# Context in both orders from the host, rotation of the last unit in front of the input's low part, high-part products of both halves first

## The diff under test

The host lays the context out in four forms, as it is and with its halves exchanged, each in both orders (position by feature and feature by position), once for either half of the partitions; the tables come in both orders too. One load of 512 KB a tile replaces two of 64 KB. VectorE rotates both orders in three operations of 512 elements in place of five of 128 or 256. The turning of the context on TensorE and its copy on ScalarE are gone, and with them the block-diagonal buffer and the memset that zeroed it. VectorE rotates unit 11 before it makes the low part of the next tile's input. Unit 0 does the eight products with the input's high part, of both halves, before the four with its low part.

```diff
-                    sp.dma_start(kv_in[0:DC], kv_tiles[t]).then_inc(kv_loaded, 16)
-                    sp.dma_start(kv_in[DC:P], kv_tiles[t]).then_inc(kv_loaded, 16)
+                    sp.dma_start(kv_in[:], ctx_kv[t]).then_inc(kv_loaded, 16)
...
-            pool.memset(kv_bd[:], 0.0).then_inc(zeroed, 1)
...
-                copy_kvt(t)
...
             def kv_rope(t):
-                dve.wait_ge(kv_loaded, 32 * t + 32)
-                c = cosk[:].unsqueeze(1).broadcast_to([P, TB, DC])
-                dve.tensor_tensor(kvc[:], kv_in[:], c, ALU.mult).then_inc(kv_scaled, 1)
-                half = DC // 2
-                for a in range(2):
-                    mine, other = slice(a * half, a * half + half), slice((1 - a) * half, (1 - a) * half + half)
-                    dve.tensor_tensor(kvs[:, :, mine], kv_in[:, :, other],
-                                      sink[:, mine].unsqueeze(1).broadcast_to([P, TB, half]),
+                dve.wait_ge(kv_loaded, 16 * t + 16)
+                for part, (out, table) in enumerate(((kvc, cosk), (kvs, sink))):
+                    dve.tensor_tensor(out[:], kv_in[:, part], table[:].unsqueeze(2).broadcast_to([P, 2, TB, DC]),
                                       ALU.mult).then_inc(kv_scaled, 1)
...
-                for e in range(2):
-                    rows = slice(DC * e, DC * e + DC)
-                    dve.tensor_tensor(kv_bd[rows, :, DC * e:DC * e + DC], kvc[rows], kvs[rows],
-                                      ALU.add).then_inc(kv_rotated, 1)
+                dve.tensor_tensor(kv[:], kvc[:], kvs[:], ALU.add).then_inc(kv_rotated, 1)
...
+                    rope(t, n)
                     if n == 11 and more:
                         split_xt(t + 1)
-                    rope(t, n)
...
-                for half in range(2):
-                    steps = [(k, ws, xs) for xs, ws in THREE for k in range(KX)]
-                    for i, (k, ws, xs) in enumerate(steps):
-                        if n == 0 and half == 0 and i == len(steps) - KX:
-                            pe.wait_ge(xt_ready, t + 1)
...
+                steps = [(half, k, ws, xs) for half in range(2) for xs, ws in THREE for k in range(KX)]
+                if n == 0:
+                    steps.sort(key=lambda step: step[3] == LO)
+                high, whole = 2 * KX, 3 * KX
+                for i, (half, k, ws, xs) in enumerate(steps):
+                    if n == 0 and i == 2 * high:
+                        pe.wait_ge(xt_ready, t + 1)
...
-            def turn_kv(t):
-                pe.wait_ge(kv_rotated, 2 * t + 2)
-                if peeled(t, 0):
-                    pe.wait_ge(n_ready, 3)
-                for b in range(TB):
-                    mm = pe.transpose(kv_bank[:, b * P:(b + 1) * P], kv_bd[:, b, :], ident[:])
-                mm.then_inc(kvt_turned, 1)
...
-                                               kvt_bd[rows, b, rows], start=True, stop=True)
+                                               kv[rows, 1, b, :], start=True, stop=True)
...
-                                           kv_bd[rows, b, rows], prob_t[rows, b % 2, quarter * TILE:(quarter + 1) * TILE],
+                                           kv[rows, 0, b, :], prob_t[rows, b % 2, quarter * TILE:(quarter + 1) * TILE],
...
-                turn_kv(t)
```

More of the change, by code:

```diff
@@ L75, in block_kernel @@
     out_tiles = out.rearrange("(t s p) c -> t s p c", s=SUBS, p=P)
-    kv_tiles = ctx_kv.rearrange("(t b) l d -> t l b d", b=TB)
     with ExitStack() as stack:
@@ L105, in block_kernel @@
         ropeq = sb("ropeq", [P, 2, 2, 2, S])
-        cosk = sb("cosk", [P, DC])
-        sink = sb("sink", [P, DC])
+        cosk = sb("cosk", [P, 2, DC])
+        sink = sb("sink", [P, 2, DC])
         ident = sb("ident", [P, P])
@@ L125, in block_kernel @@
         latent = sb("latent", [P, TB, PAIRS, S])
[L126 to L130, removed]
+        kv_in = sb("kv_in", [P, 2, 2, TB, DC])
+        kvc = sb("kvc", [P, 2, TB, DC])
+        kvs = sb("kvs", [P, 2, TB, DC])
+        kv = sb("kv", [P, 2, TB, DC])
         stage = ExitStack()
@@ L175, in block_kernel @@
         d_bank = [bank[0], bank[4]]
-        x2_bank, x_bank, kv_bank = [bank[1]], bank[2], bank[3]
+        x2_bank, x_bank = [bank[1]], bank[2]
         f_last = {NT - 2: [q_ps[0], bank[1], lat_ps, bank[1], lat_ps, bank[1]],
@@ L247, in block_kernel @@
         kv_rotated = sem("kv_rotated")
-        kvt_turned = sem("kvt_turned")
-        kvt_ready = sem("kvt_ready")
         sc_begun = sem("sc_begun")
@@ L390, in body @@
                     if not peeled(t, 0):
-                        sp.wait_ge(kv_rotated, 2 * t)
-                    sp.dma_start(kv_in[0:DC], kv_tiles[t]).then_inc(kv_loaded, 16)
-                    sp.dma_start(kv_in[DC:P], kv_tiles[t]).then_inc(kv_loaded, 16)
+                        sp.wait_ge(kv_rotated, t)
+                    sp.dma_start(kv_in[:], ctx_kv[t]).then_inc(kv_loaded, 16)
                 if more:
@@ L537, in copy_latent @@
                 last.then_inc(lat_ready, 1)
[L539 to L542, removed]
             def exp(u, b, groups=range(2 * BLK)):
@@ L658, in check_ffn @@
                 if i == 0:
-                    act.wait_ge(zeroed, 3)
+                    act.wait_ge(zeroed, 2)
                 act.activation(src.bitcast(F32), w[:, LO].bitcast(F32), ACT.Square,
@@ L838, in kv_rope @@
             def kv_rope(t):
-                dve.wait_ge(kv_loaded, 32 * t + 32)
-                c = cosk[:].unsqueeze(1).broadcast_to([P, TB, DC])
-                dve.tensor_tensor(kvc[:], kv_in[:], c, ALU.mult).then_inc(kv_scaled, 1)
-                half = DC // 2
-                for a in range(2):
-                    mine, other = slice(a * half, a * half + half), slice((1 - a) * half, (1 - a) * half + half)
-                    dve.tensor_tensor(kvs[:, :, mine], kv_in[:, :, other],
-                                      sink[:, mine].unsqueeze(1).broadcast_to([P, TB, half]),
+                dve.wait_ge(kv_loaded, 16 * t + 16)
+                for part, (out, table) in enumerate(((kvc, cosk), (kvs, sink))):
+                    dve.tensor_tensor(out[:], kv_in[:, part], table[:].unsqueeze(2).broadcast_to([P, 2, TB, DC]),
                                       ALU.mult).then_inc(kv_scaled, 1)
-                dve.wait_ge(kv_scaled, 3 * t + 3)
-                if peeled(t, 0):
-                    dve.wait_ge(zeroed, 2)
-                else:
+                dve.wait_ge(kv_scaled, 2 * t + 2)
+                if not peeled(t, 0):
                     dve.wait_ge(ctx_done, SUBS * t)
-                for e in range(2):
-                    rows = slice(DC * e, DC * e + DC)
-                    dve.tensor_tensor(kv_bd[rows, :, DC * e:DC * e + DC], kvc[rows], kvs[rows],
-                                      ALU.add).then_inc(kv_rotated, 1)
+                dve.tensor_tensor(kv[:], kvc[:], kvs[:], ALU.add).then_inc(kv_rotated, 1)
             def groups(ap):
@@ L1147, in q_unit @@
                     pe.wait_ge(lat_ready, GROUPS * t + n // QC)
-                for half in range(2):
-                    steps = [(k, ws, xs) for xs, ws in THREE for k in range(KX)]
-                    for i, (k, ws, xs) in enumerate(steps):
-                        if n == 0 and half == 0 and i == len(steps) - KX:
-                            pe.wait_ge(xt_ready, t + 1)
-                        mm = pe.matmul(q_ps[n % 2][:, half * TILE:(half + 1) * TILE], a_w[:, ws, k, g, kind, half, :],
-                                       xt[:, xs, k, :], start=(i == 0), stop=(i == len(steps) - 1))
+                steps = [(half, k, ws, xs) for half in range(2) for xs, ws in THREE for k in range(KX)]
[5 more added lines that the diff above has]
+                        pe.wait_ge(xt_ready, t + 1)
+                    first = i == 0 if n == 0 else i % whole == 0
+                    last = i >= 2 * whole - 1 or i == 2 * high + KX - 1 if n == 0 else i % whole == whole - 1
+                    mm = pe.matmul(q_ps[n % 2][:, half * TILE:(half + 1) * TILE], a_w[:, ws, k, g, kind, half, :],
+                                   xt[:, xs, k, :], start=first, stop=last, skip_group_check=(n == 0))
                 mm.then_inc(q_ready, 1)
@@ L1178, in to_latent @@
                 mm.then_inc(lat_done, 1)
-            def turn_kv(t):
-                pe.wait_ge(kv_rotated, 2 * t + 2)
-                if peeled(t, 0):
-                    pe.wait_ge(n_ready, 3)
-                for b in range(TB):
-                    mm = pe.transpose(kv_bank[:, b * P:(b + 1) * P], kv_bd[:, b, :], ident[:])
-                mm.then_inc(kvt_turned, 1)
             def scores(u, half, ending, last=False):
                 if half == 0:
-                    pe.wait_ge(kvt_ready, u + 1)
+                    pe.wait_ge(kv_rotated, u + 1)
+                    if peeled(u, 0):
+                        pe.wait_ge(n_ready, 3)
                     pe.wait_ge(lat_ready, GROUPS * u + GROUPS)
@@ L1458 @@
```

(10 more changed lines are left out.)

## The computation

```python
# 32 sequences of 64 positions, 256 wide; context of 64 x 64 for each sequence
q = layernorm(x) @ Wq.T                      # 16 heads of 128
q_big = rope(einsum(q, w_kc_q))              # 192 a head
kv_r = kv_c * cos + rotate_half(kv_c) * sin  # the context, rotated
scores = (q_big @ W_qr) . (kv_r @ W_kr)      # 64 x 64 for each head, no scaling
ctx_c = softmax(scores) @ kv_r               # back on the 64-wide context
x = x + (ctx_c @ w_kc_kv.T) @ Wo.T
x = x + down(silu(gate(ln)) * up(ln)), ln = layernorm(x)   # integer weights with scales
```

## Where the time went without the edit

| what | value |
|---|---|
| median of three runs | 410.47 us (409.66 to 413.21) |
| the profiled execution | 409.68 us, span 407.9 us |
| TensorE busy | 389.2 us (95%) |
| VectorE busy | 295.7 us (73%) |
| ScalarE busy | 205.7 us (50%) |
| GpSimd busy | 223.0 us (55%) |
| chain that ended last, by engine | PE 83%, DVE 8%, ACT 4% |
| context turned, TensorE, L1185 | 4.8 us |
| turned context copied, ScalarE, L541 | 4.7 us |
| context rotated, VectorE, L841, L845 and L855 | 3.8, 6.6 and 6.7 us |

### Profiler output for the unedited kernel

How to read it: one execution, slowest core, us unless ns; L and a number is a source line. 1 busy time by engine, 2 the same in 40 slices (tenths; PEclk the granted TensorE clock), 3 DMA queues, 4 the chain that set the end, 5 groups by cost and what they waited for, 6 DMA issues and landing times.

```text
span 407.9 us, 12206 instructions
## 1 busy us (share of the span) xinstructions
PE 389.2 (95%) x4549; PEld 347.1 (85%) x4549; DVE 295.7 (73%) x661; ACT 205.7 (50%) x781; POOL 223.0 (55%) x224
## 2 busy tenths in 40 slices
PE   7899988999999999999999999999999999996995
PEld 7788767888989899898989988998989998975784
DVE  2569966686778867787778687787778677857664
ACT  2349639403871268413961367324950387128523
POOL 1239657433874558435864568435854487342434
PEclk9999999999999999999999999999999999997899
DMA  8996032112110030002200031003100121010000
GB/s 282 328 303 210 9 88 56 27 28 64 44 34 17 24 109 26 26 26 81 60 26 23 29 90 32 19 26 96 45 26 26 51 57 27 24 44 25 2 28 29
DMA packets 33087, 26.21 MB, mean 64 GB/s; under 512 B 11040, under 2 KB 32416, under 8 KB 33056
## 3 DMA queue, kind: packets, MB, share of 16 engines
q1 hardware_dynamic: 26912, 20.46, 17.6%
q10 hardware_dynamic: 6144, 5.32, 4.5%
HBM read 15.28 MB, written 2.10 MB: 43 GB/s over the span
## 4 chain that ended last, share of the span: by engine, by line
PE 83%; DVE 8%; ACT 4%; issue 3%; POOL 2%; POOLq 0%; ACTq 0%; DVEq 0%
PE banks L1153 30%; PE banks L1245 11%; PE banks L1176 10%; PE banks L1276 9%; PE banks L1291 4%; PE banks L1236 4%; PE banks L1223 4%; PE banks L1209 3%; PE banks L1095 3%; ACT prob L552 2%; POOL q_long L448 1%; PE banks L1402 1%; DVE qsin L835 1%; DVE rowmax L863 1%; DVE kvs L845 1%
## 5 line engine op out<-in xcount | busy, mean ns | idle before, releaser
L1153 PE MATMUL banks<-xt,a_w 128*128 128x256 f32 x1152 | 157.9, 286 | 2.1 <-DVE a_w L944 1.2
L1153 PEld LDWEIGHTS banks<-xt,a_w 128*128 128x128 f32 x1152 | 142.6, 189 | 6.9 <-issue 3.0
L448 POOL TENSOR_TENSOR q_long<-q_long,qsin 128x512 f32<-128x512 f32 x64 | 83.1, 1299 | 94.9 <-DVE qsin L835 94.6
L552 ACT ACTIVATE prob<-banks,rowmax 128x64 f32<-128x64 f32 x224 | 67.8, 363 | 22.4 <-DVE rowmax L863 22.4
L835 DVE TENSOR_TENSOR qsin<-banks,ropeq 128x512 f32<-128x512 f32 x96 | 65.3, 680 | 0.0
L535 ACT ACTIVATE latent<-banks 128x512 f32<-128x512 f32 (+1 forms) x39 | 19.7, 526 | 86.2 <-PE banks L1176 85.8
L834 DVE TENSOR_TENSOR q_long<-banks,ropeq 128x512 f32<-128x512 f32 x64 | 43.9, 686 | 23.4 <-PE banks L1153 23.0
L552 ACT ACTIVATION_READ_ACCUMULATOR prob<-banks,rowmax 128x1 f32 x224 | 56.2, 258 | 0.0
L448 POOL TENSOR_TENSOR q_mixed<-q_mixed,qsin 128x512 f32<-128x512 f32 x32 | 41.0, 1280 | 27.5 <-DVE qsin L835 27.4
L1276 PE MATMUL banks<-x2t,gu_w 128*128 128x256 f32 x352 | 52.2, 291 | 1.2 <-ACT x2t L586 0.7
L1276 PEld LDWEIGHTS banks<-x2t,gu_w 128*128 128x128 f32 x352 | 45.4, 191 | 7.0 <-issue 5.0
(11 more groups left out here) (94 smaller groups left out, 528.6 us busy)
## 6 DMA issues: line engine op xcount, KB each, us to landing
q_short<-q_mixed SPq DMA_DIRECT2D x64, 64.0 KB, 2.0
q_short<-q_mixed SPq DMA_DIRECT2D x128, 32.0 KB, 1.9
xn<-in_x SPq DMA_DIRECT2D x8, 256.0 KB, 3.0
wq_in<-in_wq SPq DMA_DIRECT2D x8, 256.0 KB, 6.8
wq_in<-in_wo_t ACTq DMA_DIRECT2D x4, 512.0 KB, 5.3
xres<-in_x SPq DMA_DIRECT2D x8, 256.0 KB, 2.8
out_y<-y SPq DMA_DIRECT2D x16, 128.0 KB, 1.7
wkcq_in<-in_w_kc_q SPq DMA_DIRECT2D x8, 192.0 KB, 6.6
```

The lines of the kernel that those rows point to most:

```text
L448: pool.tensor_tensor(q, q, qsin[:, n % 2, :], ALU.add).then_inc(q_summed, 1)
L552: last = act.activation(prob[:, b, cols], s_bank[2 * (b // 2) + g % 2][:, at:at + S], ACT.Exp, bias=rowmax[:, b, g:g + 1], accum_out=rowsu ...
L1153: mm = pe.matmul(q_ps[n % 2][:, half * TILE:(half + 1) * TILE], a_w[:, ws, k, g, kind, half, :], xt[:, xs, k, :], start=(i == 0), stop=(i ...
```

## Forecast, written ahead of the run

TensorE was taken to set the time in steady tiles. Gains of 3.0, 0.7, 0.4 and 0.3 us sum to 4.4 us, less 0.4 us for VectorE; from 409.7 to 410.5 us this gave 405.9 us, range 404.2 to 408.4.

## Measured

New time over old: 0.994, so faster.

| kernel | median of its executions | against before (95% interval) |
|---|---|---|
| before | 411.80 us (20 executions, 409.66 to 413.67) | 1 |
| the change | 409.26 us (20 executions, 407.77 to 410.70) | 0.994 (0.9924 to 0.9955) |

The change is 2.5 us faster, 0.6%, and not the 4.0 us of the forecast; 409.26 us lies above its range. The forecast counted from 409.7 to 410.5 us, of three executions; the twenty have a median of 411.80 us.

What follows compares the result with a forecast made beforehand.

Steps and rivals of the forecast that it cites:

- The start: Start of the kernel: one memset less before the identity may give 0.3 us.
- strongest way to miss: VectorE slows more, each end waits 0.6 us for the low part, context load delays weights 1 us: 410.5 us.
- The transposes: Four context transposes on TensorE go: 0.6 us a tile, 4.8 us over eight; five steady ends give 3.0 us.
- the earlier unit 0: Steady tile ends: unit 0 begins 0.6 us earlier, asks for the low part at 318.6; ready near 318.5.
- Behind tile 0: End of tile 0: transposes were free there; rotating unit 11 first brings its sum forward 0.7 us.
- Behind tile 1: End of tile 1: less cover for the earlier start, given 0.4 us.
- Behind tile 7: End of tile 7: the sum of unit 11 is the next wait, so no gain.
- VectorE's rotation of the context: Three 128x512 operations take 2.1 to 2.9 us; possible low-part lateness of about 0.2 us an end, 0.4 us taken off.

## Looking back

### Why the prediction was wrong

The measured outcome, 2.5 us faster, is made of a gain of 0.44 us at every end of a tile from tile 2 on and a loss of about 1 to 2 us at the start. With tile 0's context load moved behind the feed-forward weights, the kernel was 4.3 to 4.6 us faster than before (406.4 and 407.7 us, six executions each). So the gain comes from the removed transposes and the reorder together, and most of what was missing went to that load.

409.26 us lies 3.4 us above the 405.9 us of the forecast. The gain accounts for 1.5 us of that: 4.0 us were expected and 2.5 measured. The other 1.9 us are the starting point, 409.7 to 410.5 us from three executions (4.0 us less is 405.7 to 406.5 us), where twenty have a median of 411.80 us. From the forecast's own starting point a gain of 2.5 us would have ended inside its range, so that the time lies outside it is in part the chance of those three executions.

- The start. The forecast took a gain of 0.3 us there, from a memset less in front of the identity. It put the larger context load at nothing in its sum and named it only in its strongest way to miss, at 1 us. This step failed. The identity was ready 0.33 us earlier (TensorE's first product at 1.54 against 1.87 us), and unit 0's order removed a wait of 0.39 us for the first input's low part. But that lead, 0.84 us by unit 5, ended at unit 6, which needs a folded weight whose high part ScalarE copies. ScalarE's issue of the first Wo load stood in front of that copy, lasted 4.22 us (2.47 before) and ended at 28.97 us (28.06 before). TensorE waited 1.5 us, and tile 1's input was turned 0.95 us later than before. The list of waits before the change did not show this, since TensorE came to that weight just in time. With the load moved behind the feed-forward weights the issue ended at 27.7 us, and tile 1's input was turned 0.3 to 0.4 us earlier than before. The load's price alone is less sure: 384 KB more at the start of the kernel before made it 0.6 us slower, with an interval from 0.3 us faster to 1.6 us slower.
- The transposes were put at 0.60 us a tile, from the sum of their busy time. This term was mis-sized: from start to start they held TensorE's queue 0.43 us, and a tile went from 44.88 to 44.43 us (mean from tile 3 to tile 7). Over the four tiles that this mean spans and one more end it is 2.2 us in place of 3.0.
- That the earlier unit 0 would just find its input's low part, behind the rotation of unit 11 and its own eight high products, held: there was no wait for it in these tiles. What the forecast did not say is that in these tiles the removal alone is worth next to nothing. With the context in both orders but the old order of rotation and of unit 0, a tile stayed at 44.85 us and the kernel took 412.4 us. With the reorder alone (rotation of unit 11 first, unit 0's high products first) and the transposes kept, the tile stayed at 44.87 us and the kernel took 410.3 us. With the context in both orders and the rotation first, but unit 0 half by half, the tile was 44.63 us and the kernel took 411.1 us. All three together give 44.43 us; unit 0's order without the early rotation was not run. At the end of a tile TensorE's queue and the chain over VectorE and GpSimd to the latent products (those that make latent queries of three rotated units) were equally long. Before the change the sum of unit 11 ended at 320.28 us and the latent products began 0.38 us later; with the context change alone, where they waited for that sum, they began 0.35 us behind it. So at these ends a gain on one chain alone was worth next to nothing.
- Behind tile 0 the forecast had 0.7 us. It was 0.25 us: the wait for the sum of unit 11 (1.42 us) went, but the input's high part was now waited for 0.75 us in place of 0.31, its low part 0.59 us, and the query rows that a DMA moves 0.58 us. Behind tile 1 it had 0.4 us, and the traces show 0.78, in which the 0.44 us of the transposes are contained.
- Behind tile 7 nothing was expected. The wait for the sum of unit 11 grew from 0.85 to 1.28 us, by what the transposes had covered: this held.
- VectorE's rotation of the context was put at 2.1 to 2.9 us a tile, with 0.4 us taken off for it. From tile 2 on it took 2.05 us, and no wait came of it; the 0.4 us were not needed.

Still open: the change gains 2.5 us by its timings and leads by 1.45 us in its trace where tile 7's input is turned. With tile 0's context load moved it is 4.6 against 2.73 us and, timed again, 4.3 against 3.09. The profiled execution of the kernel before lies 2.1 us under that kernel's median, and no trace shows where its other executions spent that time. One part that differs shows at the end: from the issue of the last output stores it is 2.8 to 3.0 us to the end in five of the eight traces, that of the kernel before among them, and 4.6 to 4.8 us in three, that of the change among them, though no edit touches these stores. In tile 1 the change lost 0.44 us, in one stretch of score products with a gap of 0.20 us that waits for nothing in the profile; one of the two traces with the load moved does not show this loss.

### What to carry to other kernels

Take the price of removed TensorE work from the starts of the weight loads around it, not from summed busy time, and then ask which other engine's chain ends at the same point: where two are equally long, shorten both or expect nothing. Before a load grows at the start of a program, look for an engine that issues loads and computes as well, since a longer queue can hold its computation. A lead won ahead of a point that another engine sets is lost there.

### What the runs showed of the hardware

The issue of a 512 KB load by ScalarE took 2.5 to 4.2 us behind the feed-forward weights, and 0.37 to 0.42 us for the next one. ScalarE finished the copies that were queued in front of it and then computed nothing until the issue ended: 1.59 us in the kernel before, 3.34 us in the change. The end of that issue lay at 28.8 to 29.5 us in the four kernels with 384 KB more in front and at 27.7 to 28.4 us in the other four, although SyncE issued those bytes and not ScalarE. The Trainium skill ("DMA: Bandwidth & Descriptors", Issuing engines are not separate DMA queues) says that DMAs issued from different engines run on the same 16 DMA engines. The traces agree: the gate and up weights, on ScalarE's queue, landed about 1.3 us later in the change than before, though they were issued 0.8 us earlier.

An operation of VectorE on 128x512 elements with both inputs in SBUF took 0.68 us in tile 6, but 1.25 to 2.21 us in tile 0. In the trace after, the rotation of the context in tiles 0 and 6:

```profile
42.08 1.25 DVE L829 TENSOR_TENSOR kvc<-kv_in,cosk 128x512 f32<-128x512 f32 x1
...
43.25 1.78 DVE L829 TENSOR_TENSOR kvs<-kv_in,sink 128x512 f32<-128x512 f32 x1
...
45.06 2.21 DVE L834 TENSOR_TENSOR kv<-kvc,kvs 128x512 f32<-128x512 f32 x1
...
309.00 0.68 DVE L829 TENSOR_TENSOR kvc<-kv_in,cosk 128x512 f32<-128x512 f32 x1
309.60 0.68 DVE L829 TENSOR_TENSOR kvs<-kv_in,sink 128x512 f32<-128x512 f32 x1
...
310.32 0.69 DVE L834 TENSOR_TENSOR kv<-kvc,kvs 128x512 f32<-128x512 f32 x1
```

Beside the last one in tile 0 ran a long subtraction on GpSimd, which was itself slow, 2.28 us for a form that took 1.88 us before the change, there beside VectorE's operations on 128x128 elements:

```profile
44.44 2.28 POOL L453 TENSOR_TENSOR down_w<-down_in,down_w 128x768 fp32r<-128x768 f32 x1
```

Beside the three operations in tile 6 GpSimd ran nothing longer than 0.65 us. That the two engines held each other up is an inference from these overlaps; no run took one of them away.
